# A block with selective scan and routed experts: Silu for the shared tiles' gate in the last phase, and both score functions in one step

## The chip, the cores and the metric

One core of one Trainium2 chip. The metric is the device time of one execution in microseconds; the median of the runs is compared.

## What is computed

Input x is (2, 2048, 256) in f32. A modulation vector (silu(c) @ wmod) gives shifts, scales and gates.

```
h = layernorm(x) * (1 + ca) + sa
x = x + ga * mamba(h)            # in_proj to 96, conv of 3, silu, selective scan over 16 states, out_proj
h = layernorm(x) * (1 + cb) + sb # H
logits = h @ router_w.T          # 8 experts, the best one
score = sigmoid(max logit)
routed = down[e](up(score*h) * silu(gate(score*h)))          # e: the token's expert
shared = (silu(h @ shared_gate_w) * (h @ shared_up_w)) @ shared_down_w
x = x + gb * (shared + routed)
```

The 4096 tokens are 32 tiles of 128. For the experts, tokens are sorted into at most 39 tiles of one expert each.

## The kernel before

Each engine has its own instruction stream, written out by hand; semaphores (wait_ge, then_inc) order them. The tokens go through in NC = 4 chunks of U = 8 tiles. Three `walk`s over 24 scan slots do the scan of a chunk and, three slots a tile, the shared expert of the chunk before. At the end of the fourth walk the shared expert has done 18 tiles. The rest is the last phase: `end_step(s)` for s = 0 to 15, and `step5(s)` for the 39 routed tiles, which begins at s = JOIN = 14.

In `end_step(s)`, with FIRST_END = 19, tile q = 18 + s has its gate and up products on PE (two banks of PSUM from `gate_bank(q)`), ACT's function of the gate (L984, into sg), and DVE's products into av (L1469, L1470). Tile q - 1 = 17 + s has its av transposed (PE L1687), copied high by ACT (L990) and its low part taken by DVE (L1476). Tile 16 + s has its down product (PE) and is added into R (DVE L1480).

The gate is silu(g) = g * (1 + tanh(g/2)) / 2. ACT makes tanh(g/2), DVE makes (tanh + 1) * up and multiplies by g; the factor 1/2 is in the down weights, which are prepared with 0.5 * gb (L1314). In `step5` the gate is ACT's Silu and one product (L1014, L1496).

Besides, in the last phase:
- BURST: in s = 4 to 7 the last eight tiles are transposed, two a step (PE `in8`, ACT `high8` L976, DVE `low8` L1430), and their logits made (`router8` L1692, `logits8` L1434). `in8(1)` waits until `low8(0)` is done.
- The score functions of chunks 2 and 3: DVE `score_max` (L1253), ACT `score_tanh` (L870), DVE `score_end` (L1258), then ACT's eight `scaled` (L895) for each chunk, which multiply the rows of H by their scores. In s = 5 and 7 stand the tanhs, in s = 6 and 8 the `score_end`s, in s = 6 to 9 four `scaled` each.
- SP's `rows_h` (L452) stores the scaled rows of H to DRAM (semaphore xh), four stores for the two chunks, and behind them `rows_r` stores R.
- The routing: DVE `one_hot` (s = 8), `running_counts` and `expert_ends` (9), `places` and `one_hot_rows(0)` (10, L1384), `one_hot_rows(1)` (11), `one_hot_tiles` (12), `row_ids` (13). PE has a product for it in s = 9 (waits for one_hot) and in s = 13 (waits for the one-hot tiles). `one_hot_rows(0)` overwrites rows of H and waits for xh. `row_ids` releases POOL's gathers (L649), with which the routed tiles begin.

ACT's functions are in table sets; a table load is put in automatically ahead of a function whose set isn't loaded.

Of the kernel before, what the change touches and what calls it, by code (L numbers as in the profile page):

```python
# [7 lines left out]
ALU = mybir.AluOpType  # L8
ACT = mybir.ActivationFunctionType
# [8 lines left out]
NC = L // CH  # L18
TPC = CH // P
U = B * TPC  # L20
# [79 lines left out]
def flat(ap):  # L100
    return ap.rearrange("p a n -> p (a n)")


def adaln_block(nc, x, lnw, lnb, inW, convw, convb, xW, dtW, dtb, alog, dpar, outW, rW, guW, dnW,
                sgW, suW, sdW, cond, wmod, consts, selc, out):
    ctx = ExitStack()
    with ctx:
        def sb(name, shape, dt=F32):
            return ctx.enter_context(nc.sbuf_tensor(name, shape, dt))

        def sem(name):
            return ctx.enter_context(nc.semaphore(name))
# [29 lines left out]
        sg = sb("sg", [P, 2, FF])  # L142
        av = sb("av", [P, 2, FF])
# [93 lines left out]
        PS = ctx.enter_context(nc.psum_tensor("PS", [P, 8, CH], F32))  # L237
# [7 lines left out]
        S = {n: sem("s_" + n) for n in names}  # L245
# [6 lines left out]
        def tok(c, u):  # L252

            if u < 0:
                c, u = c - 1, u + U
            return (u // TPC) * (NT // B) + c * TPC + u % TPC
# [4 lines left out]
        def Rt(c, u):  # L261
            return flat(R[:, bass.ds(tok(c, u), 1), :])

        def Ht(c, u):
            return flat(H[:, bass.ds(tok(c, u), 1), :])
# [130 lines left out]
        def gate_bank(q):  # L396

            return 0 if q % 2 else 4
# [289 lines left out]
        def _(act):  # L688
# [175 lines left out]
            def rows_in(f, u):  # L864
                nc.scalar.activation(Ht(f, u), Rt(f, u), ACT.Identity, bias=nm[:, 0, u % U:u % U + 1],
                                     scale=rs[:, 0, u % U:u % U + 1]).then_inc(S["n3"], 1)

            def score_tanh(f):
                act.wait_ge(S["smx"], f + 1)
                nc.scalar.activation(scores(f), scores(f), ACT.Tanh, scale=0.5).then_inc(S["stn"], 1)  # L870
# [21 lines left out]
            def scaled(f, u):  # L892
                act.wait_ge(S["sco"], f + 1)
                t = tok(f, u)
                nc.scalar.activation(Ht(f, u), Ht(f, u), ACT.Copy, scale=SCO[:, t:t + 1]).then_inc(S["hs3"], 1)  # L895
# [76 lines left out]
            def high8(v):  # L972
                act.wait_ge(S["ht"], Q3 + v + 1)
                if v == 0:
                    act.wait_ge(S["xe"], 16 * B * (NC - 2))
                nc.scalar.activation(flat(hT8[:, v, 0]), PS[:, bank8(v), 0:D], ACT.Copy).then_inc(S["htv"], 1)  # L976

            def end_step(s):
                if (q := FIRST_END + s) < Q3:
                    act.wait_ge(S["ht"], q + 1)  # L980
                    nc.scalar.activation(flat(hT[:, q % 2, 0, :, :]), PS[:, 2, 0:D], ACT.Copy).then_inc(S["htv"], 1)
                if (q := FIRST_END + s - 1) < NT:
                    act.wait_ge(S["gg"], q + 1)
                    nc.scalar.activation(sg[:, q % 2, :], PS[:, gate_bank(q), :], ACT.Tanh, scale=0.5).then_inc(S["sgs"], 1)  # L984
                if (v := BURST.get(s)) is not None:
                    high8(v)
                    high8(v + 1)
                if (q := FIRST_END + s - 2) < NT:
                    act.wait_ge(S["atp"], q + 1)
                    nc.scalar.activation(flat(aT[:, q % 2, 0, :, :]), PS[:, 6, :], ACT.Copy).then_inc(S["atv"], 1)  # L990
                if s < 3:
                    rows_in(NC - 2, U - 3 + s)
                if s == 3:
                    act.wait_ge(S["nm3"], NC)
                    for u in range(2):
                        rows_in(NC - 1, u)
                if s == 4:
                    for u in range(2, U):
                        rows_in(NC - 1, u)
                if s == 5:  # L1000
                    score_tanh(NC - 2)
                if s == 7:
                    score_tanh(NC - 1)
                if s in (6, 7, 8, 9):
                    for u in range(TPC):
                        scaled(NC - 2 + (s - 6) // 2, (s - 6) % 2 * TPC + u)

            def step5(s):
                if s < RT:
# [17 lines left out]
        def _(v):  # L1027
            V = nc.vector
            ch = Chain(v, S["dch"])
# [168 lines left out]
            def aggregate(which, rvs):  # L1198

                for u in range(U):  # L1200
                    ch.inc(V.bn_aggr(mv[:, which, u, :], st[:, u, :]))
                ch.wait()
                V.tensor_scalar(rs[:, which, :], mv[:, which, :, 1], EPS, None, ALU.add).then_inc(S[rvs], 1)

            def mean_term(which, c, sqs, nms):

                v.wait_ge(S[sqs], c + 1)
                V.scalar_tensor_tensor(nm[:, which, :], mv[:, which, :, 0], -1.0, rs[:, which, :], ALU.mult, ALU.mult) \
                    .then_inc(S[nms], 1)

            def y_out(c, X):

                v.wait_ge(S["y"], c * NTILE + (NA if X == 0 else NTILE))
                V.scalar_tensor_tensor(ysb[:, X, :], uu(c, X), par[:, X, 5:6], PS[:, 3, :],
                                       ALU.mult, ALU.add).then_inc(S["ye"], 1)
# [40 lines left out]
            def score_end(f):  # L1256
                v.wait_ge(S["stn"], f + 1)
                V.tensor_scalar(scores(f), scores(f), 0.5, 0.5, ALU.mult, ALU.add).then_inc(S["sco"], 1)  # L1258
# [77 lines left out]
            spread, scale = tmp[:, 0, :], tmp[:, 1, :]  # L1336
# [99 lines left out]
            def end_step(s):  # L1436
                f = NC - 1
                if s == 0:
                    y_out(f, 1)
                if s == 6:  # L1440
                    score_end(NC - 2)
                if s == 8:
                    score_end(NC - 1)
                if (q := FIRST_END + s) < Q3:
                    v.wait_ge(S["htv"], q + 1)
                    V.tensor_tensor(flat(hT[:, q % 2, 1, :, :]), PS[:, 2, 0:D], flat(hT[:, q % 2, 0, :, :]),
                                    ALU.subtract).then_inc(S["htl"], 1)
                if s < U // 2:
                    v.wait_ge(S["o"], f * U + 2 * s + 2)
                    pair = flat(R[:, tok(f, 2 * s):tok(f, 2 * s) + 2, :])  # L1450
                    V.tensor_tensor(pair, pair, PS[:, 7, :], ALU.add).then_inc(S["x1"], 2)
                    v.wait_ge(S["x1"], f * U + 2 * s + 2)
                    for i in (2 * s, 2 * s + 1):
                        ch.inc(V.bn_stats(st[:, i, :], Rt(f, i)))
                if s == U // 2 - 1:
                    v.wait_ge(S["n3"], f * U)
                    ch.wait()
                    aggregate(0, "rv3")
                    mean_term(0, f, "sq3", "nm3")
                if (q := FIRST_END + s - 1) < NT:  # L1460
                    if q < Q3:
                        v.wait_ge(S["rt"], q + 1)
                        V.tensor_copy(LG[:, tok(q // U, q % U), :], PS[:, 3, D:D + E]).then_inc(S["lgc"], 1)
                        if q == Q3 - 1:
                            score_max(NC - 2)
                    p = q % 2
                    v.wait_ge(S["gu"], q + 1)
                    v.wait_ge(S["sgs"], q + 1)
                    ch.link(V.scalar_tensor_tensor(av[:, p, :], sg[:, p, :], 1.0, PS[:, gate_bank(q) + 1, :], ALU.add, ALU.mult))  # L1469
                    V.tensor_tensor(av[:, p, :], av[:, p, :], PS[:, gate_bank(q), :], ALU.mult).then_inc(S["a"], 1)  # L1470
                if (u := BURST.get(s)) is not None:
                    low8(u)
                    low8(u + 1)
                if (q := FIRST_END + s - 2) < NT:
                    v.wait_ge(S["atv"], q + 1)
                    V.tensor_tensor(flat(aT[:, q % 2, 1, :, :]), PS[:, 6, :], flat(aT[:, q % 2, 0, :, :]),  # L1476
                                    ALU.subtract).then_inc(S["atl"], 1)
                if s >= 1 and (q := FIRST_END + s - 3) < NT:
                    v.wait_ge(S["y3"], q + 1)
                    V.tensor_tensor(Rt(q // U, q % U), Rt(q // U, q % U), PS[:, 3, 0:D], ALU.add).then_inc(S["r3"], 1)  # L1480
                if u is not None:
                    logits8(u)
                    logits8(u + 1)
                    if u + 2 == U:
                        score_max(NC - 1)
                routing(s)
# [519 lines left out]
```

## Time and profile before

| | us |
|---|---|
| median of 3 runs | 711.65 (711.33 to 716.96) |
| the profiled execution's own time | 713.52 |
| its span in the profile | 711.7 |
| PE busy | 594.8 (84%) |
| DVE busy | 545.0 (77%) |
| ACT busy | 337.1 (47%) |
| POOL busy | 441.7 (62%) |

The span runs from the first to the last instruction that the profile shows; the execution's own time has some microseconds around it. A busy share is an average over all stages; what bounds one stage is read in that stage's own stretch. "Idle before <- X" in a row of the timeline is the idle time of the engine ahead of this instruction and what ended it.

### The profile page before, as it was taken

To read this page: it belongs to the slowest core of one execution; us is meant where nothing else is said; L and a number is where in the kernel's file an instruction comes from. 1 tells how busy PE (TensorE), PEld (TensorE's weight loads), DVE (VectorE), ACT (ScalarE), POOL (GpSimd) and SP (SyncE) were. 2 spreads that over 40 slices of the span, in tenths; PEclk is the share of its full clock that TensorE was granted. 3 is DMA by queue.
4 is the path that set the end of the run, shared out by engine and by line. 5 is a ranking of instruction groups with operands and counts; after the bars stand their busy time and mean duration, and the time that the engine had idled before them with its cause. 6 is when DMAs were issued, how large, how long until landed. Compare 5 with 4: busy or idle time off the path is not lost.

```text
span 711.7 us, 11111 instructions
## 1 busy us (share of the span) xinstructions
PE 594.8 (84%) x3232; PEld 350.2 (49%) x3232; DVE 545.0 (77%) x1075; ACT 337.1 (47%) x706; POOL 441.7 (62%) x444
## 2 busy tenths in 40 slices
PE   4766767877867889988888799799679999999993
PEld 1442444343332345544455456575456666666662
DVE  4878998898878698889998987568846666666663
ACT  0358456688446665568554463453133333333330
POOL 1166786567998689987776782520077766666622
PEclk9899789999987999999999999999899999999998
DMA  7802222324656456454955559913043232222310
GB/s 220 227 1 83 77 80 60 105 77 127 210 167 185 138 159 186 141 172 153 308 176 166 181 171 381 419 54 129 30 118 101 88 88 86 72 85 89 85 32 9
DMA packets 58188, 96.75 MB, mean 136 GB/s; under 512 B 12008, under 2 KB 29683, under 8 KB 57012
## 3 DMA queue, kind: packets, MB, share of 16 engines
q1 hardware_dynamic: 49300, 80.27, 35.3%
q0 software_dynamic: 5616, 14.43, 7.1%
q10 hardware_dynamic: 3216, 1.35, 0.8%
q8 instruction: 30, 0.49, 0.3%
q14 instruction: 26, 0.21, 0.1%
HBM read 70.58 MB, written 26.35 MB: 136 GB/s over the span
## 4 chain that ended last, share of the span: by engine, by line
PE 52%; DVE 22%; issue 11%; ACT 7%; POOL 5%; DMA 2%; SPq 0%; DVEq 0%; POOLq 0%; ACTq 0%
PE PS L1680 9%; PE PS L1681 9%; PE PS L1682 9%; PE PS L1623 5%; DVE WR L1228 5%; DVE PS L1221 4%; PE PS L1687 3%; POOL WR L595 2%; PE PS L1666 2%; PE PS L1524 2%; PE PS L1558 2%; PE PS L1576 2%; PE PS L1566 1%; PE PS L1614 1%; DVE av L1272 1%
## 5 line engine op out<-in xcount | busy, mean ns | idle before, releaser
L595 POOL TENSOR_TENSOR WR<-WR 128x512 f32<-128x512 f32 x96 | 126.6, 1321 | 44.6 <-DVE WR L1228 41.7
L1228 DVE TENSOR_TENSOR_SCAN WR<-WR,PS 128x512 f32<-128x512 f32 x96 | 122.9, 1280 | 12.4 <-issue 5.9
L1623 PE MATMUL PS<-WR,CST 128*128 128x512 f32 x192 | 107.8, 644 | 5.1 <-POOL WR L595 3.0
L848 ACT ACTIVATE WR<-H,WR 128x512 f32<-128x512 f32 x96 | 68.7, 716 | 28.8 <-DVE WR L1228 28.6
L1614 PE MATMUL PS<-WR 96*128 96x512 bf16 x96 | 38.8, 405 | 50.3 <-DVE WR L1228 48.8
L649 POOL DMA_INDIRECT H<-xs,idin x39 | 39.1, 1003 | 60.6 <-DVEq L1406 49.0
L1496 DVE TENSOR_TENSOR av<-sg,PS 128x512 f32<-128x512 f32 x39 | 26.8, 688 | 65.1 <-ACT sg L1014 65.1
L666 POOL DMA_INDIRECT out<-yb,idout x39 | 39.6, 1015 | 50.0 <-DVE yb L1510 31.5
L1221 DVE TENSOR_TENSOR PS<-H,PS 128x512 f32<-128x512 f32 x96 | 65.7, 684 | 1.2 <-PE PS L1614 1.1
L1014 ACT ACTIVATE sg<-PS 128x512 f32<-128x512 f32 x39 | 23.3, 597 | 86.0 <-PE PS L1682 86.0
L1680 PE MATMUL PS<-WR,hT 128*128 x156 | 59.1, 379 | 0.7 <-issue 0.7
L1681 PE MATMUL PS<-WR,hT 128*128 x156 | 59.1, 379 | 0.0
L1682 PE MATMUL PS<-WR,hT 128*128 x156 | 59.1, 379 | 0.0
L1614 PEld LDWEIGHTS PS<-WR 96*128 96x128 bf16 x96 | 9.5, 99 | 77.6 <-DVE WR L1228 62.9
L1687 PE MATMUL PS<-CST,av 128*128 128x128 f32 x284 | 43.8, 278 | 4.0 <-DVE aT L1476 3.7
L1623 PEld LDWEIGHTS PS<-WR,CST 128*128 128x128 f32 x192 | 38.5, 205 | 16.2 <-POOL WR L595 7.2
L656 POOL DMA_INDIRECT H<-xr,idin x39 | 38.2, 979 | 11.9 <-issue 11.3
L1687 PEld LDWEIGHTS PS<-CST,av 128*128 128x128 f32 x284 | 35.5, 143 | 16.8 <-DVE av L1470 4.6
L1680 PE MATMUL PS<-WR,aT 128*128 x156 | 42.5, 273 | 1.1 <-DVE yb L1507 1.1
L1681 PE MATMUL PS<-WR,aT 128*128 x156 | 42.5, 273 | 0.0
L1682 PE MATMUL PS<-WR,aT 128*128 x156 | 42.5, 273 | 0.0
L1558 PEld LDWEIGHTS PS<-av,WR 128*128 128x128 f32 x192 | 26.1, 211 | 18.3 <-ACT av L744 14.6
(258 smaller groups left out, 1533.8 us busy)
## 6 DMA issues: line engine op xcount, KB each, us to landing
WR<-crows SPq DMA_DIRECT2D x64, 192.0 KB, 3.3
WR<-wsp SPq DMA_DIRECT2D x8, 1536.0 KB, 14.5
WR<-crows SPq DMA_DIRECT2D x64, 128.0 KB, 3.3
WR<-in_L_ffn_gate_up_proj SPq DMA_DIRECT2D x32, 256.0 KB, 3.3
wsp<-yb SPq DMA_DIRECT2D x24, 256.0 KB, 2.1
wsp<-WR SPq DMA_DIRECT2D x24, 256.0 KB, 2.1
WR<-crows SPq DMA_DIRECT2D x64, 64.0 KB, 3.5
WR<-in_L_ffn_down_proj SPq DMA_DIRECT2D x16, 256.0 KB, 3.1
```

The source lines that it names most:

```text
L595: nc.gpsimd.tensor_tensor(g[:, k % 2, :], hs[:, k % NH, :], cs[:, k % NCS, :], ALU.mult).then_inc(S["g"], 1)
L666: gp.indirect_dma_start(out=of, out_offset=bass.IndirectOffsetOnAxis(ap=idout[:, t:t + 1], axis=0), in_=yb[:, t % 2, :], in_offset=None, b ...
L848: nc.scalar.activation(dA[:, k % 2, :], dl(c, X), ACT.Exp, scale=Apar[:, i:i + 1]) \
L1221: ch.link(V.tensor_tensor(PS[:, i % 2, :], ww(c, X), PS[:, i % 2, :], ALU.mult))
L1228: V.tensor_tensor_scan(hs[:, k % NH, :], dA[:, k % 2, :], PS[:, i % 2, :], state[:, i:i + 1], ALU.mult, ALU.add).then_inc(S["sc"], 1)
L1558: last = T.matmul(PS[:, 7, X * P:(X + 1) * P], winT[:, m, k, :], zT[:, i % 2, b, k, :], start=(j == 0), stop=(j == n - 1))
L1614: T.matmul(PS[:, i % 2, :], sel[0:SR, i, :], parts(c, SR), start=True, stop=True) \
L1623: T.matmul(PS[:, 3, :], ident, g[:, (c * NTILE + i) % 2, :], start=(i in (0, NA)), stop=(i in (NA - 1, NTILE - 1))).then_inc(S["y"], 1)
L1680: T.matmul(o, lhs[:, 0, k, :], wh(k), start=(k == 0), stop=False)
L1681: T.matmul(o, lhs[:, 0, k, :], wl(k), start=False, stop=False)
L1682: last = T.matmul(o, lhs[:, 1, k, :], wh(k), start=False, stop=(k == n - 1))
L1687: last = T.transpose(PS[:, 6, k * P:(k + 1) * P], av[:, p, k * P:(k + 1) * P], ident)
```

## The change

In s = 1 to 13 ACT takes Silu of the gate instead of tanh of its half, and DVE makes one operation of it, (silu * 2) * up; the 2 undoes the 1/2 in the down weights. Step s = 0 (tile 18) stays as it was. Both `score_tanh`s stand in s = 7, both `score_end`s at the head of s = 8, the eight `scaled` of chunk 2 in s = 8 and those of chunk 3 in s = 9.

```diff
--- before.py
+++ after.py
@@ -981,7 +981,8 @@
                     nc.scalar.activation(flat(hT[:, q % 2, 0, :, :]), PS[:, 2, 0:D], ACT.Copy).then_inc(S["htv"], 1)
                 if (q := FIRST_END + s - 1) < NT:
                     act.wait_ge(S["gg"], q + 1)
-                    nc.scalar.activation(sg[:, q % 2, :], PS[:, gate_bank(q), :], ACT.Tanh, scale=0.5).then_inc(S["sgs"], 1)
+                    nc.scalar.activation(sg[:, q % 2, :], PS[:, gate_bank(q), :], ACT.Silu if s >= 1 else ACT.Tanh,
+                                         scale=1.0 if s >= 1 else 0.5).then_inc(S["sgs"], 1)
                 if (v := BURST.get(s)) is not None:
                     high8(v)
                     high8(v + 1)
@@ -997,13 +998,12 @@
                 if s == 4:
                     for u in range(2, U):
                         rows_in(NC - 1, u)
-                if s == 5:
+                if s == 7:
                     score_tanh(NC - 2)
-                if s == 7:
                     score_tanh(NC - 1)
-                if s in (6, 7, 8, 9):
-                    for u in range(TPC):
-                        scaled(NC - 2 + (s - 6) // 2, (s - 6) % 2 * TPC + u)
+                if s in (8, 9):
+                    for u in range(U):
+                        scaled(NC - 2 + s - 8, u)
 
             def step5(s):
                 if s < RT:
@@ -1437,9 +1437,8 @@
                 f = NC - 1
                 if s == 0:
                     y_out(f, 1)
-                if s == 6:
+                if s == 8:
                     score_end(NC - 2)
-                if s == 8:
                     score_end(NC - 1)
                 if (q := FIRST_END + s) < Q3:
                     v.wait_ge(S["htv"], q + 1)
@@ -1466,8 +1465,12 @@
                     p = q % 2
                     v.wait_ge(S["gu"], q + 1)
                     v.wait_ge(S["sgs"], q + 1)
-                    ch.link(V.scalar_tensor_tensor(av[:, p, :], sg[:, p, :], 1.0, PS[:, gate_bank(q) + 1, :], ALU.add, ALU.mult))
-                    V.tensor_tensor(av[:, p, :], av[:, p, :], PS[:, gate_bank(q), :], ALU.mult).then_inc(S["a"], 1)
+                    if s == 0:
+                        ch.link(V.scalar_tensor_tensor(av[:, p, :], sg[:, p, :], 1.0, PS[:, gate_bank(q) + 1, :], ALU.add, ALU.mult))
+                        V.tensor_tensor(av[:, p, :], av[:, p, :], PS[:, gate_bank(q), :], ALU.mult).then_inc(S["a"], 1)
+                    else:
+                        V.scalar_tensor_tensor(av[:, p, :], sg[:, p, :], 2.0, PS[:, gate_bank(q) + 1, :], ALU.mult, ALU.mult) \
+                            .then_inc(S["a"], 1)
                 if (u := BURST.get(s)) is not None:
                     low8(u)
                     low8(u + 1)
```

## Rows read from the trace of the kernel before

**Rows 1.** Busy time by stretch: stretch, length, five engines, PE clock, DMA share, GB/s
```profile
440.00:473.00 33.00, 29.43 (x253) 19.91 (x252) 19.20 (x55) 15.51 (x33) 14.40 (x19) 1.00 0.71 301
...
486.60:510.30 23.70, 17.47 (x96) 10.21 (x94) 22.62 (x51) 5.07 (x10) 0.00 (x0) 0.93 0.26 90
...
522.98:691.20 168.22, 168.22 (x1096) 110.98 (x1097) 103.15 (x216) 54.70 (x111) 107.86 (x109) 1.00 0.30 86
```

**Rows 2.** DVE's timeline in step 4: start, duration, engine, line, operation, tiles
```profile
455.35 0.68 DVE L1469 SCALAR_TENSOR_TENSOR av<-sg,PS 128x512 f32<-128x512 f32 x1
456.06 0.69 DVE L1470 TENSOR_TENSOR av<-av,PS 128x512 f32<-128x512 f32 x1
456.67 0.42 DVE L1430 TENSOR_TENSOR H<-PS,H 128x256 bf16<-128x256 f32 x1
```

**Rows 3.** Timeline of ACT: table loads, and an ACTIVATE right behind one
```profile
67.79 1.28 ACT L848 ACT_TABLE_LOAD   x1
69.09 0.72 ACT L848 ACTIVATE WR<-H,WR 128x512 f32<-128x512 f32 x1
...
522.71 1.28 ACT L1014 ACT_TABLE_LOAD   x1
```

**Rows 4.** The chain that ended last, at step 4: start, duration, what
```profile
455.50 1.68 issue
```

**Rows 5.** Timeline of ACT in steps 4, 7, 8 and 9
```profile
455.54 0.38 ACT L976 ACTIVATE H<-PS 128x256 bf16<-128x256 f32 x1 [1.16 <-PE PS L1666]
...
474.06 0.60 ACT L990 ACTIVATE aT<-PS 128x512 bf16<-128x512 f32 x1
...
476.70 0.21 ACT L870 ACTIVATE SCO<-SCO 128x8 f32<-128x8 f32 x1 [2.04 <-DVE SCO L1253]
476.81 1.69 ACT L895 ACTIVATE H<-H,SCO 128x256 f32<-128x256 f32 x4
478.41 0.57 ACT L984 ACTIVATE sg<-PS 128x512 f32<-128x512 f32 x1
...
485.79 1.69 ACT L895 ACTIVATE H<-H,SCO 128x256 f32<-128x256 f32 x4
```

**Rows 6.** Timeline of PE in steps 5 and 8
```profile
464.68 0.69 PE L1692 MATMUL PS<-wrp,H 128*128 128x8 bf16 x16
...
477.95 0.38 PE L1682 MATMUL PS<-WSh,H 128*128 128x512 bf16 x1
478.16 0.60 PE L1687 MATMUL PS<-CST,av 128*128 128x128 f32 x4
...
479.80 0.27 PE L1682 MATMUL PS<-WSh,aT 128*128 128x256 bf16 x1
```

**Rows 7.** Timeline of DVE in steps 7 to 13
```profile
475.19 0.68 DVE L1476 TENSOR_TENSOR aT<-PS,aT 128x512 bf16<-128x512 f32 x1
...
479.09 0.69 DVE L1469 SCALAR_TENSOR_TENSOR av<-sg,PS 128x512 f32<-128x512 f32 x1 [1.98 <-ACT sg L984]
...
480.42 0.68 DVE L1476 TENSOR_TENSOR aT<-PS,aT 128x512 bf16<-128x512 f32 x1
...
485.93 0.69 DVE L1476 TENSOR_TENSOR aT<-PS,aT 128x512 bf16<-128x512 f32 x1 [0.72 <-ACT aT L990]
...
491.68 0.69 DVE L1469 SCALAR_TENSOR_TENSOR av<-sg,PS 128x512 f32<-128x512 f32 x1 [0.21 <-DVE eidi L1365]
...
497.36 2.29 DVE L1384 TENSOR_TENSOR H<-tmp,CST 128x2048 bf16<-128x2048 f32 x1
...
510.25 0.67 DVE L1469 SCALAR_TENSOR_TENSOR av<-sg,PS 128x512 f32<-128x512 f32 x1
```

**Rows 8.** Line 452, SP's stores of the scaled rows: time to landing
```profile
DMA to landing us min/median/max: 2.8/3.4/4.4
```

**Rows 9.** Busy time by stretch, where the granted clock is low
```profile
501.50:504.90 3.40, 3.19 (x16) 2.51 (x17) 3.37 (x5) 0.60 (x1) 0.00 (x0) 0.51 0.45 154
...
511.80:515.10 3.30, 3.30 (x17) 2.56 (x16) 0.69 (x1) 0.60 (x1) 0.00 (x0) 0.50 0.02 5
```

## The prediction

> **What bounds the kernel now.** I read three things in this order: the busy time by stretch, the chain of what ended last, and the engines' timelines from 455 to 517 us. The busy times give the stages [rows 1]. From 440 to 473 us, while shared-expert tiles, projections and the burst of input transposes run together, PE is busy 29.43 of 33.00 us: PE is the bound, with gaps. From 486.60 to 510.30 us, in which the router's bookkeeping is woven between the last shared tiles, DVE is busy 22.62 of 23.70 us and PE only 17.47: DVE is the bound. From 522.98 to 691.20 us, the routed tiles, PE is busy without a break (168.22 of 168.22); this stage isn't touched, and it begins when the gather has landed that the routing releases. So time saved by ACT or DVE counts only where it moves that gather, and the first two stretches have to be walked step by step. I number the steps as the code does: s = 0 to 15, and step s does the gate of tile 18 + s.
>
> **The change, part by part.** Removed: in the steps s = 1 to 13 one DVE product each (L1470); what is left is one scalar_tensor_tensor of the form L1469 already has. Product to product the pair stands 0.71 us apart (455.35 to 456.06) [rows 2], so a DVE that is never waiting gains 0.71 us a step. ACT's operation in these steps stays one ACTIVATE of the same shape; the Silu that the routed tiles use is taken at the same duration. What each step gives:
>
> *s = 1 to 3*: nothing. DVE waits there for PE, and the copy of the logits for which PE waits in turn stands ahead of the products. The first Silu's table load lies in ACT's wait for the gate matmuls. I take 0; the bounds are one load lost (1.28 us [rows 3]) and one product won (0.71).
>
> *s = 4*: PE stands still for 1.68 us from 455.50 [rows 4]. Its next work is the input transpose of the second burst tile, which waits for low8 of the first (L1430). That runs on DVE behind both products, at 456.67 [rows 2]. ACT's half of that tile, started at 455.54, takes 0.38 us and is done at 455.92 [rows 5], so with one product gone L1430 starts at 455.96. Gain on PE: 0.70.
>
> *s = 5*: the burst's router starts late (464.68) and lasts 0.69 us [rows 6]; it waits for the low parts behind the same pair. I take 0.15 (bounds 0 and 0.2). From here PE runs nearly without gaps to step 8, so the 0.85 is carried along.
>
> *s = 7 and 8*: today ACT does the last tanh of the scores at 476.70, then four `scaled` (L895, to 478.50), and only then the gate's tanh at 478.41, so that DVE's product waits until 479.09 though PE's up product ends at 477.95 + 0.38 = 478.33 [rows 5, 6, 7]. After the change the four `scaled` stand behind the gate. In their place come at most two table loads (exp's set to Silu's and back; whether tanh is in Silu's set no row shows, so none is the other bound). The first load fits into ACT's idle 2.04 us before 476.70, after the copy of 474.06 to 474.66 [rows 5]. A load of 1.28 us is followed by its ACTIVATE 1.30 us after its start (67.79, 69.09), and the one of 522.71 ran ahead of the Silu's wait for PE [rows 3]. The tanh itself comes some 0.4 us earlier, since DVE lacks a product there: L1476 of 475.19 can go at 474.7, when the ACT copy is in [rows 5, 7]. So: both tanh by 476.5, load to 477.8, Silu to 478.4, level with PE's 478.33. With no load it is PE's 478.33 just the same. DVE's product starts at 478.4 and is the only one; then the low part L1476 needs ACT's copy, which follows PE's transposes (478.16 + 0.60 = 478.76, then 0.6) at 479.4, against 480.42 today; and the residual add needs PE's down product, 479.80 + 0.27 = 480.07 [rows 6, 7]. Net gain at the start of one_hot: 0.9.
>
> *s = 9*: DVE waits 0.72 us for ACT's copy, which stands behind PE's routing matmuls and so behind one_hot [rows 7]. The product removed here only makes this wait longer: 0.
>
> *s = 10, 11, 12*: DVE goes through without a wait; 3 x 0.71 = 2.13. *s = 13*: its product comes at 510.25, after hot_tiles has released PE [rows 7]; the chain goes on over PE: 0.
>
> Sum: 0.70 + 0.15 + 0.9 + 2.13 = 3.88, so 3.9 us.
>
> **What is moved, and who stands behind it.** The eight `scaled` of the first score function go from s = 6, 7 to s = 8, and s = 9 gets all eight of the second. Four take 1.69 us [rows 5], of which the last is 0.49 and the others 0.40 apart, so eight take 3.3 us. Behind them stands the Silu of the next step: in s = 9 it ends some 0.5 us after one_hot, but DVE then still has about 1 us to spare before the copy that it waits for anyway; in s = 10 the Silu is ready 2 us before DVE comes to it. SP's four stores of the scaled rows wait for them. The last is issued when the last `scaled` is done: 485.79 + 1.69 = 487.5 today [rows 5]; afterwards the step begins 1.75 us earlier and has 1.6 us more of them, so 487.4. The longest landing was 4.4 us [rows 8], so 491.8. DVE's one_hot_rows, which overwrites these rows, comes at 497.36 - 1.75 - 0.71 = 494.9 [rows 7]: 3 us in hand. The load of the table at 522.71 goes away, which frees nothing, as it lay in a wait.
>
> **Clock.** PE was granted 0.51 from 501.50 to 504.90 and 0.50 from 511.80 to 515.10 [rows 9], both times shortly after it had stood idle for DVE. The first lies beside DVE's work. The second is on the chain (transposes and the last down product, before the row numbers), where half clock for 3.3 us costs about 1.65 us. I assume that both stay.
>
> **The forecast.** The profiled execution has a span of 711.70 us, and its own time was 713.52; the sum gives a span of 707.8 and 709.6 for such a run. Against the median of the three runs, 711.65 (their range 711.33 to 716.96), it is 711.65 - 3.9 = 707.8 us.
>
> **Rivals.**
> 1. *The clock moves.* PE's gaps shift against one another. If the second half-clock stretch falls beside the chain: 707.8 - 1.65 = 706.1. If one more falls onto it, say at the first routed tiles, which follow another idle stretch: 709.4. Both stretches of before speak for it; which way it goes no row tells. Chance 0.13 each.
> 2. *PE doesn't pass on step 4's gain* because another input (POOL's scaled rows, ACT's six rows_in) is as late: 711.65 - 3.03 = 708.6. Against it: these come behind the same ACT copy and shift too. Chance 0.12.
> 3. *A switch costs twice its load*, 2.6 us. Then the first load isn't over at 476.3 but at 477.2, the Silu of s = 8 ends at 480.7, and DVE's low part starts 0.9 us later than today instead of 0.9 earlier: 707.8 + 1.8 = 709.6. Against it is the 1.30 us from load to ACTIVATE [rows 3]. Chance 0.04. The Trainium skill (ScalarE: Activation LUTs, What ACT_TABLE_LOAD costs) gives 1283 ns for the load and about 1380 ns of drain besides for each switch to another set. The trace agrees with the load, not with a drain behind it. By that rule, with 2.66 us a switch, the time would be some 709.7.
> 4. *Slower: the stores of the scaled rows.* They come in a lump, and one_hot_rows waits for the last. The wait starts to cost when the last lands after 494.9; it eats the whole gain and makes the kernel slower when it lands after 498.8, 11.4 us after issue against 4.4 at most today. 13 us would give 713.3. SP has nothing else to do there but two more stores behind them. Chance 0.03.
> 5. *No gain at all*, because the gather waits for something else than the routing, or DVE's shortened steps only wait longer for PE: 711.6. Against it: DVE 95% busy [rows 1]. Chance 0.05.
>
> The forecast as summed, within 0.8 us: 0.50. The range takes in the clock on either side, the missing step 4 and the slow switch, and a spread like that of the two lower runs: 705.2 to 710.6. About 1% (7.1 us) is what a measurement of this kernel can tell from no change. Faster than 704.5 needs the clock's gain and another 1.6 us: 0.06. Slower than 718.8: 0.03. Within 1%: 0.91.
>
> **What would show each step.** DVE: 12 to 13 fewer L1470-like products, and per step in s = 10 to 12 one operation less between the bookkeeping groups. PE's gap of 1.68 us at step 4 shrinks to about 1.0. The product of s = 8 starts as PE's up product ends, and not after `scaled`. At most two more table loads around the two score tanhs. POOL's first gather starts 3.9 us earlier, and from there to the end everything stands as before. The prediction is wrong if the gather moves by much less than 3.9 us, if one_hot_rows shows a wait for the stores, if the routed stage is longer than before, or if the granted clock below 1 covers other stretches of the chain.

## The result and the profile after

The median of 20 runs is 708.35 us (706.67 to 712.60); the kernel before, 20 runs, 712.0 (710.98 to 717.36). The ratio is 0.994, with a 95% interval of 0.9921 to 0.9959, so 2.9 to 5.6 us less. The forecast was 707.8 in a range of 705.2 to 710.6, and within 1% of no change. The profiled execution has a span of 707.0 us (before 711.7) and a time of its own of 708.82.

The busy time by stretch, for the stretches that answer to [rows 1]; the second covers the same work as there (from DVE's residual add of s = 9 to its product of s = 13):

```profile
440.00:472.30 32.30, 29.44 (x254) 20.05 (x253) 16.35 (x50) 13.82 (x28) 14.41 (x19) 1.00 0.69 293
...
484.94:506.41 21.47, 15.76 (x96) 9.35 (x94) 20.50 (x47) 6.54 (x14) 0.00 (x0) 1.00 0.36 123
...
519.00:687.00 168.00, 168.00 (x1098) 110.95 (x1097) 103.03 (x216) 54.03 (x111) 106.76 (x108) 1.00 0.29 85
```

PE does the work of the first stretch (29.44 us busy, before 29.43) in 32.30 us instead of 33.00; in the second, 2.2 us shorter, DVE is still the busy one (20.50 of 21.47, [rows 1] 22.62 of 23.70). The routed stage runs without a break as before.

DVE's timeline after, in the last phase; L1472 is the single product (it stands for L1469 and L1470), L1479 the low part (before L1476), L1341 the start of one_hot:

```profile
431.71 0.69 DVE L1469 SCALAR_TENSOR_TENSOR av<-sg,PS 128x512 f32<-128x512 f32 x1
...
455.51 0.68 DVE L1472 SCALAR_TENSOR_TENSOR av<-sg,PS 128x512 f32<-128x512 f32 x1
456.11 0.42 DVE L1430 TENSOR_TENSOR H<-PS,H 128x256 bf16<-128x256 f32 x1
...
477.58 0.69 DVE L1472 SCALAR_TENSOR_TENSOR av<-sg,PS 128x512 f32<-128x512 f32 x1 [1.65 <-PE PS L1685]
478.65 0.69 DVE L1479 TENSOR_TENSOR aT<-PS,aT 128x512 bf16<-128x512 f32 x1 [0.38 <-ACT aT L991]
...
479.67 0.41 DVE L1341 TENSOR_REDUCE yb<-LG 128x32 f32<-128x256 f32 x1
...
484.26 0.69 DVE L1479 TENSOR_TENSOR aT<-PS,aT 128x512 bf16<-128x512 f32 x1 [1.19 <-ACT aT L991]
...
490.01 0.69 DVE L1472 SCALAR_TENSOR_TENSOR av<-sg,PS 128x512 f32<-128x512 f32 x1 [0.21 <-DVE eidi L1365]
...
494.97 2.29 DVE L1384 TENSOR_TENSOR H<-tmp,CST 128x2048 bf16<-128x2048 f32 x1
...
506.41 0.67 DVE L1472 SCALAR_TENSOR_TENSOR av<-sg,PS 128x512 f32<-128x512 f32 x1
```

To lay two profiles side by side I count from the start of DVE's product of s = 0, since everything ahead of it is the same program in both:

```profile
431.55 0.68 DVE L1469 SCALAR_TENSOR_TENSOR av<-sg,PS 128x512 f32<-128x512 f32 x1
```

That start is at 431.55 before and 431.71 after; so after's times have to be taken 0.16 us earlier. (Over all profiles of this study it lies between 429.15 and 435.16, although nothing ahead of it was changed. These 6.0 us are as much as the runs of one kernel differ, 5.9 us after and 6.4 before, so this may be most of what scatters them; only profiled executions show it.) From there, in us:

| | before | after | difference |
|---|---|---|---|
| product of s = 4 | 23.80 | 23.80 | 0 |
| low part of s = 8 | 48.87 | 46.94 | -1.93 |
| start of one_hot | 49.79 | 47.96 | -1.83 |
| product of s = 13 | 78.70 | 74.70 | -4.00 |
| POOL's first gather | 85.67 | 80.04 | -5.63 |
| first routed product of DVE | 94.85 | 90.03 | -4.82 |
| end of the span | 280.15 | 275.29 | -4.86 |

Three things make up the 4.86 us: DVE's walk to s = 13 gives 4.00; between there and the first gather another 1.63; and then 0.81 is given back before the first routed product (the last 0.04 comes behind it). The second and the third go with the clock, as the experiments below bear out. The residual work of s = 13, at 0.50 before [rows 9], now runs at full clock, and the first routed tile, at full clock before, at half (stretch, length, busy times, granted clock in the third column from the right):

```profile
507.74:511.80 4.06, 3.87 (x37) 3.10 (x33) 2.52 (x11) 1.19 (x2) 0.05 (x1) 1.00 0.01 4
515.30:518.70 3.40, 3.40 (x16) 2.32 (x15) 0.88 (x3) 0.77 (x2) 2.49 (x4) 0.51 0.30 96
```

The first half-clock stretch of [rows 9], beside DVE's work, is gone too: the second row of the busy times has 1.00. It cost next to nothing before, as the steps s = 10 to 12 account for 2.17 us where three products are 2.13.

### The profile page after: what moved, and what is told of

The parts are those of the page before. It is cut to its first block, busy times and chain, and to the rows that moved or that the text cites. A ratio compares the mean times of both kernels' runs of the same rounds, so it can differ in the third digit from the quotient of the medians.

```text
span 707.0 us, 11098 instructions
## 1 busy us (share of the span) xinstructions
PE 592.7 (84%) x3232; PEld 349.1 (49%) x3232; DVE 537.1 (76%) x1062; ACT 337.0 (48%) x706; POOL 441.3 (62%) x444
## 4 chain that ended last, share of the span: by engine, by line
PE 54%; DVE 20%; issue 10%; ACT 7%; POOL 5%; DMA 2%; SPq 0%; DVEq 0%; POOLq 0%; ACTq 0%
PE PS L1683 10%; PE PS L1684 10%; PE PS L1685 10%; PE PS L1626 5%; DVE WR L1228 5%; PE PS L1690 4%; DVE PS L1221 4%; POOL WR L595 2%; PE PS L1669 2%; PE PS L1527 2%; PE PS L1561 2%; PE PS L1579 2%; PE PS L1569 1%; PE PS L1617 1%; DVE av L1272 1%
## 5 line engine op out<-in xcount | busy, mean ns | idle before, releaser
L649 POOL DMA_INDIRECT H<-xs,idin x39 | 39.2, 1005 | 55.7 <-DVEq L1406 44.1
```

## The experiments

All marks are counted from the start of DVE's product of s = 0, as in the table above. "End" is the end of the span from there.

| kernel | product s = 13 | first gather | first routed product | end |
|---|---|---|---|---|
| before | 78.70 | 85.67 | 94.85 | 280.15 |
| before, second profile | 78.70 | 85.57 | 94.62 | 279.93 |
| after | 74.70 | 80.04 | 90.03 | 275.29 |
| after, second profile | 74.72 | 80.06 | 90.01 | 275.25 |
| e1, moves only | 77.97 | 83.31 | 93.29 | 278.50 |
| e2, Silu only | 74.68 | 80.02 | 90.02 | 275.25 |
| e3, Exp for the scores | 74.69 | 80.03 | 89.95 | 275.18 |
| e4, after, gap before the gathered tile filled | 74.69 | 80.03 | 89.09 | 274.42 |
| e5, before, gap before the one-hot tiles filled | 78.67 | 84.00 | 93.82 | 279.14 |
| e6, old form in s = 4 | 75.40 | 82.37 | 92.52 | 277.77 |
| e7, old form in s = 1, 2, 3, 9, 13 | 75.06 | 81.98 | 91.11 | 276.35 |
| e8, old form in s = 10, 11, 12 | 76.84 | 83.55 | 93.57 | 278.84 |
| e9, last stores later | 74.83 | 80.17 | 90.10 | 275.52 |
| e12, after, both gaps filled | 74.70 | 80.04 | 89.06 | 274.38 |

e3, e6, e9 and the two second profiles are single executions (707.05, 710.43, 712.35, 706.93 after and 712.20 before), so only their marks are used. The edits are shown shortened.

The clock can be read from this table. From the product of s = 13 to the first gather it takes 5.3 us where the residual work runs at full clock, and 6.7 to 7.0 where it runs at half (before, e6, e7, e8). From the gather to the first routed product it takes 9.0 to 9.2 us where the first routed tile runs at full clock (before, e4, e7, e12), and 9.8 to 10.2 where it runs at half.

**e1: the moves without Silu.** Edit, against after:

```diff
-    nc.scalar.activation(sg[:, q % 2, :], PS[:, gate_bank(q), :], ACT.Silu if s >= 1 else ACT.Tanh, ...)
+    nc.scalar.activation(sg[:, q % 2, :], PS[:, gate_bank(q), :], ACT.Tanh, scale=0.5)
+    # and on DVE the two products in every step
```

> Only the score functions are moved; gate by tanh and two products in every step, as before. Mark: the start of DVE's gate product of s = 13 (510.25 us before, 506.41 after the whole change; after's clock of the trace runs 0.16 us late from s = 1 on). My walk: the four `scaled` no longer stand ahead of the gate of s = 8, so DVE's product starts with PE's up product (478.5 instead of 479.1) and two products follow: mark 0.6 us earlier than before, near 509.7 to 509.9. If the two products a step are what cost, nothing else moves. Rival (the moves themselves bring 1 us or more of the 3.8): mark at 509.2 or earlier. Rival (the lump of eight `scaled` delays the next gate): mark at 510.3 or later.

The mark is 77.97, 0.73 us earlier than before (with the start of this profile at 429.30, s = 13 stands at 507.27). DVE in s = 8, waiting for PE's product and no longer for ACT's `scaled`, and then still making two products:

```profile
476.11 0.69 DVE L1469 SCALAR_TENSOR_TENSOR av<-sg,PS 128x512 f32<-128x512 f32 x1 [1.26 <-PE PS L1685]
476.83 0.69 DVE L1470 TENSOR_TENSOR av<-av,PS 128x512 f32<-128x512 f32 x1
477.44 0.68 DVE L1479 TENSOR_TENSOR aT<-PS,aT 128x512 bf16<-128x512 f32 x1
```

So beside tanh the moves bring 0.73 us of the walk. The end is 1.65 us earlier, since here too the half-clock stretch left the residual work and came back on the first routed tile. Median 711.39 us of 10 runs, ratio 0.9985 (0.9962 to 1.0008).

**e2: Silu without the moves.**

```diff
-    if s == 7:
-        score_tanh(NC - 2)
-        score_tanh(NC - 1)
-    if s in (8, 9):
-        for u in range(U):
-            scaled(NC - 2 + s - 8, u)
+    if s == 5:
+        score_tanh(NC - 2)
+    if s == 7:
+        score_tanh(NC - 1)
+    if s in (6, 7, 8, 9):
+        for u in range(TPC):
+            scaled(NC - 2 + (s - 6) // 2, (s - 6) % 2 * TPC + u)
+    # score_end in s = 6 and 8
```

> Only Silu and the single product; score functions stay in s = 5 to 9 as before. In the trace of after no table load stands around the score tanhs, so tanh is in Silu's set and none is expected here either. My walk: with the last tanh at 475.5 four `scaled` end at 477.3, Silu of s = 8 at 477.8, and DVE's low part still waits for ACT's copy at 478.6 as in after. So the mark (DVE's product of s = 13) is at 506.4 as after the whole change: with Silu in place the moves bring nothing. Rival (the moves bring the 0.7 that they bring beside tanh): mark near 507.1.

The mark is 74.68, after's to 0.02 us, and so is the end. ACT's timeline in s = 7 and 8:

```profile
473.96 0.21 ACT L870 ACTIVATE SCO<-SCO 128x8 f32<-128x8 f32 x1 [1.64 <-DVE SCO L1254]
474.07 1.69 ACT L895 ACTIVATE H<-H,SCO 128x256 f32<-128x256 f32 x4
475.67 0.57 ACT L984 ACTIVATE sg<-PS 128x512 f32<-128x512 f32 x1
476.46 0.60 ACT L991 ACTIVATE aT<-PS 128x512 bf16<-128x512 f32 x1 [0.21 <-PE PS L1692]
```

Four `scaled` stand ahead of the gate as before, and the Silu starts 45.52 us after the product of s = 0, 0.94 later than in after. But DVE, with one product, still comes to its low part only when ACT's copy (476.46 + 0.60) is there, as in after. So the half of the change that moves the score functions brings nothing once the other half is in. Median 706.98 of only 4 runs, ratio 0.9908 (0.9878 to 0.9938).

**e3: what a table switch costs here.** In after no load stands around the score tanhs, only one ahead of the first Silu. With another function two are forced (the scores of chunks 2 and 3 are then not those of the reference):

```diff
-    nc.scalar.activation(scores(f), scores(f), ACT.Tanh, scale=0.5)
+    nc.scalar.activation(scores(f), scores(f), ACT.Exp, scale=0.5)   # last two score functions
```

> After, with Exp in place of tanh in the last two score functions (so the scores of chunks 2 and 3 aren't the reference's; all else is). Exp isn't in Silu's set (in the walks a load stands between the two), so now two table loads stand in s = 7 and 8, as my forecast had assumed. Mark: from DVE's gate product of s = 0 to that of s = 13 (before 78.70 us, after 74.70). My walk: the first load lies in ACT's wait of 1.5 us, the second ends as PE's up product ends; Silu of s = 8 ends some 0.1 us late: 74.7 to 74.8. Rival (a switch costs twice its load): the low part of s = 8 comes 1 to 2 us later, mark 75.7 to 76.8.

ACT's timeline in s = 7 and 8:

```profile
471.59 0.60 ACT L991 ACTIVATE aT<-PS 128x512 bf16<-128x512 f32 x1
472.21 1.28 ACT L870 ACT_TABLE_LOAD   x1
473.50 0.54 ACT L870 ACTIVATE SCO<-SCO 128x8 f32<-128x8 f32 x2
474.06 1.28 ACT L984 ACT_TABLE_LOAD   x1
475.35 0.60 ACT L984 ACTIVATE sg<-PS 128x512 f32<-128x512 f32 x1
476.33 0.60 ACT L991 ACTIVATE aT<-PS 128x512 bf16<-128x512 f32 x1 [0.38 <-PE PS L1690]
```

The first load starts behind the copy and lies in ACT's wait; the second ends at 475.34, and the Silu follows at once. The gate product of s = 8 is 0.16 us later than in after (46.03 against 45.87), the low part behind it isn't late, and the mark stays at 74.69. From the start of a load to the ACTIVATE behind it it is 1.29 us. The Trainium skill (ScalarE: Activation LUTs, What ACT_TABLE_LOAD costs) puts 1283 ns on the load and some 1380 ns of drain beside it on each switch; the load agrees, the drain isn't seen between these instructions.

**e6, e7 and e8: which steps count.** One edit, with other steps each time (e6: 4; e7: 1, 2, 3, 9, 13; e8: 10, 11, 12):

```diff
-    ACT.Silu if s >= 1 else ACT.Tanh
+    ACT.Silu if s >= 1 and s != 4 else ACT.Tanh
-    if s == 0:                              # DVE: two products
+    if not (s >= 1 and s != 4):
```

> After, with tanh and two products in s = 4 alone. My walk: PE's gap before the second burst transpose is back at 1.68 us (0.98 in after) and everything behind it is 0.70 later: mark (product of s = 0 to product of s = 13) 74.70 + 0.70 = 75.4. Rival (what PE loses in s = 4 it makes up before s = 8, since another input sets the pace): 74.7.

e6: mark 75.40, 0.70 later than after. The chain at s = 4, PE's gap before the second burst transpose:

```profile
454.79 1.69 issue
```

It is 1.68 before [rows 4] and 1.69 here; after has

```profile
455.66 0.98 issue
```

Nothing made it up later. The gather moved by 2.33, and not by 0.70: the residual work is back at half clock here (0.50 from 507.33 to 510.33), and the first routed tile has it as well (0.50 from 517.83 to 520.83). So one DVE product more in s = 4 also cost the 1.63 us of the clock.

> After, with tanh and two products in s = 10, 11 and 12, where DVE never waits. My walk: 3 x 0.71 = 2.13 us are given back: mark 74.70 + 2.13 = 76.8, and the first gather as much later, but for the clock: if a half-clock stretch falls on the residual work ahead of it, 1.6 us more. Rival (DVE's time is hidden here too): mark 74.7.

e8: mark 76.84, 2.14 later than after (3 x 0.71 = 2.13). The product of s = 10 is a pair again, 0.72 apart:

```profile
493.46 0.69 DVE L1469 SCALAR_TENSOR_TENSOR av<-sg,PS 128x512 f32<-128x512 f32 x1 [0.21 <-DVE eidi L1365]
494.18 0.69 DVE L1470 TENSOR_TENSOR av<-av,PS 128x512 f32<-128x512 f32 x1
494.79 0.68 DVE L1479 TENSOR_TENSOR aT<-PS,aT 128x512 bf16<-128x512 f32 x1
```

The gather moved by 3.51: 2.14 and 1.37 more, as the residual work ran partly at half clock again (0.50 from 512.16 to 515.16). Median 711.89 us of 9 runs, ratio 0.998 (0.9954 to 1.0005): with these three steps undone, little of the gain is left in the runs. But of the 3.55 us by which the end is later than in after, 2.14 are the three products and 1.4 the clock.

> After, with tanh and two products in s = 1, 2, 3, 9 and 13, where my forecast counted the removed product at nothing. Five products (3.5 us of DVE's time) are back. My walk: mark (product of s = 0 to product of s = 13) stays at 74.7, the first gather at 80.0 from the same start, and no time is lost. Rival (every DVE operation in this phase counts): mark near 74.7 + 4 x 0.71 = 77.5 and the gather 0.7 further.

e7: five products are back, and the mark is 75.06, 0.36 later, not 2.8. To the low part of s = 9 no time is lost: it starts 52.55 us after the product of s = 0 in both. The second product of s = 9 only shortens DVE's wait for ACT's copy, from 1.19 to 0.46:

```profile
479.83 0.69 DVE L1469 SCALAR_TENSOR_TENSOR av<-sg,PS 128x512 f32<-128x512 f32 x1 [0.48 <-ACT sg L984]
480.55 0.69 DVE L1470 TENSOR_TENSOR av<-av,PS 128x512 f32<-128x512 f32 x1
481.70 0.69 DVE L1479 TENSOR_TENSOR aT<-PS,aT 128x512 bf16<-128x512 f32 x1 [0.46 <-ACT aT L991]
...
487.05 0.18 DVE L1365 CAST eidi<-yb 128x39 int32<-128x39 f32 x1
487.80 0.69 DVE L1472 SCALAR_TENSOR_TENSOR av<-sg,PS 128x512 f32<-128x512 f32 x1 [0.57 <-DVE eidi L1365]
```

The 0.36 stands at the end of these rows: the product of s = 10 starts 0.57 us after the cast ahead of it, where it is 0.21 in after and before [rows 7]. This step is the new form here as there; what held it is open. The gather is 1.94 later than in after, where 80.0 and no loss was expected: this 0.36, and the residual work at half clock (0.50 from 506.15 to 508.65). The end is 1.06 later, as the first routed tile runs at full clock here. Median 708.66 of 10 runs, ratio 0.9943 (0.9919 to 0.9967), like after.

**e4, e5 and e12: the clock.** Matmuls into a PSUM bank that is overwritten later, in PE's idle time:

```diff
+    if s == 0:                    # e4, e12: step5, ahead of the wait for the first gathered tile
+        for i in range(12):
+            T.matmul(PS[:, 4, :], WSh[:, 0:P], WSh[:, 0:FF], start=True, stop=True)
+    if s == 13:                   # e5 (10 of them), e12 (12): ahead of the wait for the one-hot tiles
+        pe.wait_ge(S["a"], NT - 1)
+        for i in range(10):
+            T.matmul(PS[:, 4, :], WSh[:, 0:P], WSh[:, 0:FF], start=True, stop=True)
```

> The kernel before, plus 10 matmuls of 128x512 bf16 on PE in s = 13 ahead of the wait for the one-hot tiles, where PE is idle for 2.63 us (result overwritten; nothing is left out). Before, half clock follows from 511.8 to 515.1 on the chain. Theory (the part of the gain beyond the 3.84 us of DVE's walk is this stretch leaving the chain): clock 1.0 there, the first gather at 517.2 - 1.6 = 515.6 and, unless another half-clock stretch comes on the chain, the span near 710.1. Rival (the first gather moved for another reason): gather stays at 517.2.

e5, on the kernel before. PE's idle time before the routing's product is 0.46 us instead of 2.63, and the residual work runs at full clock; but now the first routed tile gets the half-clock stretch (third column from the right):

```profile
508.67 1.35 PE L1861 MATMUL PS<-H 128*128 128x78 bf16 x32 [0.46 <-DVE H L1393]
```

```profile
508.50:514.00 5.50, 5.06 (x64) 4.30 (x64) 3.99 (x14) 1.19 (x2) 0.14 (x1) 1.00 0.02 3
516.70:520.30 3.60, 3.48 (x17) 2.72 (x18) 0.62 (x2) 0.38 (x1) 2.85 (x3) 0.53 0.36 109
```

The gather is 1.67 earlier than before (84.00), the end only 1.01: the same trade as in the change itself, made without touching DVE. Median 710.75 of 12 runs, ratio 0.9975 (0.9953 to 0.9997).

> After, plus 12 matmuls of 128x512 bf16 on PE between the last residual work of s = 14 and the wait for the first gathered tile (their result is overwritten; no part of the computation is left out). In after PE is idle for 3.04 us there and is then granted half clock from 515.3 to 518.7, in the down product of s = 15 and the first routed tile. Theory (that half-clock stretch costs the 0.8 us by which the gain of the first gather, 5.5 us, exceeds that of the span, 4.7 us): with PE busy the clock stays at 1.0 and the span falls by 0.8 us, to about 706.2. Rival (the 0.8 us goes elsewhere, in the gathers): clock 1.0 but span 707.0. Rival (the stretch only moves into another place on the chain): span 707.0 with a half-clock stretch elsewhere.

e4, on after: full clock from the end of the residual work to the routed tiles,

```profile
510.00:519.00 9.00, 7.99 (x46) 4.39 (x45) 2.51 (x6) 1.33 (x4) 6.96 (x7) 1.00 0.46 144
```

first routed product 0.94 and end 0.87 us earlier than in after, all that was given back. Median 706.82 of 6 runs, ratio 0.9921 (0.9894 to 0.9949).

> The fastest version that follows from the account: after, plus 12 matmuls of 128x512 bf16 in PE's idle time ahead of the one-hot tiles (s = 13) and 12 ahead of the first gathered tile; their results are overwritten and nothing is left out. Expected: granted clock 1.0 from the one-hot tiles to the first routed tile, gather 80.0, first routed product 89.1, end 274.4 us after the product of s = 0; 0.9 us less than after in the profile, and some 1.6 us more than that in executions in which after would run its residual work at half clock. Rival (the extra work makes PE late for the one-hot tiles): gather later than 80.0.

e12 adds the other gap. PE's waits there are 0.84 and 0.37 us, and the clock:

```profile
507.00:519.00 12.00, 10.84 (x98) 7.71 (x99) 5.46 (x17) 1.96 (x4) 5.32 (x6) 1.00 0.20 61
```

Its marks are e4's to 0.04 us, so the first filling has nothing to do where after's residual work is at full clock anyway. Median 707.87 of 8 runs, ratio 0.9912 (0.9874 to 0.995). By the profiles e4 and e12 are the fastest versions, 0.9 us ahead of after; by the medians they can't be told from after and e2.

**Second profiles, unchanged kernels.**

> The changed kernel once more, unchanged, for one more profile. Is the place of the half-clock stretches a property of the kernel or of the single execution? If of the kernel: first gather 80.0, first routed product of DVE 90.0 and end 275.3 us after the product of s = 0, with half clock on the first routed tile, as before. If of the execution (the start of the whole phase differs by up to 6 us between profiles of the same instructions): the mark of 74.7 stays, but gather or routed product may be off by 1.6 and 0.9.

> The kernel before once more, unchanged, for one more profile. If the half-clock stretch in its residual work of s = 13 is a property of the kernel: gather at 85.7, first routed product at 94.9 and end 280.2 us after the product of s = 0. If of the single execution: the mark of 78.7 stays, the gather may come at 84.0.

Both repeat their marks, after to 0.04 us, before to 0.23, and the half-clock stretches lie where they lay: before on the residual work of s = 13, after on the first routed tile. In these two pairs the place repeats. The instructions alone don't fix it, though: e4 and after are the same up to the wait for the first gathered tile, and e4 has a half-clock stretch ahead of that (0.50 from 496.98 to 499.48, beside DVE's work, without cost: mark 74.69), which neither profile of after has.

**e9: the slower rival.** The eight `scaled` of chunk 3 go to s = 10:

```diff
-    if s in (8, 9):
+    if s in (8, 10):
         for u in range(U):
-            scaled(NC - 2 + s - 8, u)
+            scaled(NC - 2 + (s - 8) // 2, u)
```

> After, with the eight `scaled` of chunk 3 in s = 10 instead of s = 9, so that SP's last store of scaled rows is issued some 4 us later (from the product of s = 0: near 60 to 61 us instead of 56). It tests my slower rival, DVE's wait for these stores ahead of one_hot_rows(0), which starts at 63.3 in after. With a landing 2.8 to 4.4 us after issue the rows are in DRAM at 63 to 65.5, so my account says a wait of 0 to 2.2 us on DVE and a mark (product of s = 0 to that of s = 13) of 74.7 to 76.9. If it stays at 74.7 the margin of the kernel is larger than I said.

SP issues its last store at 495.1, 60.0 us after the product of s = 0 (435.08 here), instead of 487.4, 55.7 in after:

```profile
L452 SPq DMA_DIRECT2D xs<-H x8: 360/411/2281, 346.5 to 495.1; - x8
```

DVE's one_hot_rows(0) follows the cast after a gap of 0.15 us (498.31 to 498.46), which is 0.04 in after (494.93 to 494.97):

```profile
498.14 0.17 DVE L1378 CAST tmp<-posi 128x32 f32<-128x32 int32 x1
498.46 2.29 DVE L1384 TENSOR_TENSOR H<-tmp,CST 128x2048 bf16<-128x2048 f32 x1
```

The mark is 74.83, 0.13 later. If that short gap is the wait for the stores (the profile names no releaser for it), the wait begins about where the last store is issued 60 us after that start, and after has 4 us to spare, not 3.

## Why the prediction was right, and where it wasn't

- *The sum.* 3.88 us was forecast for the walk to s = 13; it is 4.00. By term: s = 4, 0.70 forecast and 0.70 measured (e6; gap 1.68 to 0.98). s = 5, 0.15 and 0.24 (from the product of s = 5 to that of s = 6 it takes 5.13 before, 4.89 after). s = 8, 0.9 and 0.89 at one_hot. s = 10 to 12, 2.13 and 2.17; e8 gives 2.14. s = 1 to 3, 9 and 13, nothing, and e7 shows that for s = 1 to 3 and 9 directly, but for 0.36 us whose cause is open; for s = 13, e1 has both products and takes 5.34 us from the mark to the gather, as after does.
- *Why 0.9 at s = 8* was attributed in part wrongly. The forecast had the limit right, the copy that the low part waits for. But it took the `scaled` behind the gate as needed to reach it ("and not after `scaled`"). e2 leaves them ahead and has the whole gain: DVE with one product is at the copy in time in either order. The moves count (0.73, e1) only beside two products.
- *The table loads.* "At most two" were allowed for around the tanhs, none came: the one load of this phase is at 432.30, ahead of the first Silu, so tanh needs none behind Silu. e3 forces both, and the account of how they hide held: 0.16 us at the product, 0 behind it. Rival 3, a switch of twice its load, falls.
- *The clock is the step that missed.* "I assume that both stay" did not hold. The stretch on the residual work left the chain, so that the first gather came 5.63 us earlier and not 3.9, and one came onto the first routed tile, which gave 0.81 back. Both halves of rival 1 happened in one kernel; their sum, 0.82 us, is why the profile moved 4.86 instead of 4.0. By the forecast's own signs, a gather 3.9 us earlier and no low clock on other stretches of the chain, this step was wrong. That one half took back part of the other, so that the total stayed near the forecast, is luck, and which of them a kernel gets is not explained: e6 differs from after by one product and has both costs. e5 shows the first half on the kernel before (1.67 at the gather), e4 undoes the second (0.87 at the end).
- *Rival 2* falls with e6. *Rival 4*, the stores, isn't near: with the last one issued 4.3 us later, in e9, DVE lost 0.13 us. *Rival 5* falls with the result.
- *The time.* The median moved by 3.65 us against 3.9 forecast, and the interval of the ratio, 2.9 to 5.6 us, holds both 3.9 and the 4.86 of the profiles. The start of this phase alone differs by up to 6 us between profiles, so the runs can't say more, and that the median is within 0.3 us of the forecast is in part luck.

## What to carry to other kernels

Before counting removed instructions, ask at each step which engine waits there: thirteen removed DVE products, some 9 us of its time, gave 4.0 us, all of it at one PE gap and the step behind it, one copy, and three steps in which DVE never waits. A saving of this size is compared from a mark just ahead of the changed phase, not by the whole span. And when a change shifts idle time on PE, look at the granted clock of what follows on the chain: here it was worth 1.6 us one way and 0.8 the other, and a dozen matmuls in an idle gap brought back the half that was lost, in the profile. Such a gain of 1.6 us is not one to count on: e6, e7 and e8, each with a few old products put back, lost it again.

## What was not expected of the hardware

The length of PE's idle time alone doesn't tell whether half clock follows. Before the routing's product of s = 13 PE is idle for 2.63 us in the kernel before, and the work after it is granted 0.50; it is idle for 2.48 in e1 and for 3.42 in after, and the work after it runs at 1.0. It is idle for 3.42 in e6 and e7 too, and there the work after it is granted 0.50. What decides is open. The rows, of PE, before, e1 and after:

```profile
510.39 1.35 PE L1857 MATMUL PS<-H 128*128 128x78 bf16 x32 [2.63 <-DVE H L1393]
```

```profile
507.42 1.35 PE L1860 MATMUL PS<-H 128*128 128x78 bf16 x32 [2.48 <-DVE H L1393]
```

```profile
506.55 1.35 PE L1860 MATMUL PS<-H 128*128 128x78 bf16 x32 [3.42 <-DVE H L1393]
```
